# Recurrent mega-kernel: the input product's gates taken in the order g, f, o, with o's copy behind the seeding of g and f, and two ScalarE copies put in separate places

**Profile.** The page is one execution under the profiler, slowest core; times in us unless marked ns, Lnnn a source line. Parts: engine busy times, 40 slices in busy tenths (PEclk is TensorE's granted clock), DMA queues, the critical chain, the costliest instruction groups (busy, mean ns, idle before and its releaser), DMA issues.

```text
span 1662.4 us, 100258 instructions
## 1 busy us (share of the span) xinstructions
PE 1565.5 (94%) x41108; PEld 1310.9 (79%) x41108; DVE 1320.2 (79%) x8596; ACT 1120.1 (67%) x7851; POOL 11.7 (1%) x12
## 2 busy tenths in 40 slices
PE   2699999999999999999999999999999999999998
PEld 1477787888878788887878888788887878888786
DVE  8688887878878787887878778787887878788674
ACT  1267676776767677676767767676676767667674
POOL 2000000000000000000000000000000000000000
PEclk6799999999999999999999999999999999999999
DMA  5000000000000000000000000000000000000000
GB/s 209 7 4 11 4 4 10 4 13 4 14 4 4 13 4 13 4 13 4 4 13 4 13 4 14 4 4 13 4 14 4 14 4 4 10 7 4 7 4 8
DMA packets 9579, 20.98 MB, mean 13 GB/s; under 512 B 1536, under 2 KB 7712, under 8 KB 8864
## 3 DMA queue, kind: packets, MB, share of 16 engines
q1 hardware_dynamic: 9120, 14.58, 2.6%
HBM read 12.48 MB, written 2.10 MB: 9 GB/s over the span
## 4 chain that ended last, share of the span: by engine, by line
PE 80%; ACT 9%; DVE 8%; issue 2%; DMA 0%; SPq 0%; DVEq 0%
PE gates L365 55%; ACT fold L706 5%; PE mm_a L318 3%; PE mm_a L354 3%; PE mm_b L336 3%; DVE state L947 3%; PE mm_a L436 3%; PE mm_b L436 2%; PE mm_b L318 2%; ACT pace L711 2%; PE mm_a L509 2%; DVE turn L966 2%; PE mm_a L286 2%; ACT pace L714 2%; PE mm_b L446 1%
## 5 line engine op out<-in xcount | busy, mean ns | idle before, releaser
L365 PEld LDWEIGHTS gates<-state,wr_h 128*128 128x128 f16 x36864 | 1009.9, 96 | 272.7 <-DVE state L947 253.4
L365 PE MATMUL gates<-state,wr_h 128*128 128x24 f16 x36864 | 1102.5, 174 | 46.0 <-DVE state L947 21.1
L706 ACT ACTIVATE fold<-gates 128x6 f32<-128x6 f32 x2048 | 362.5, 178 | 460.5 <-PE gates L365 441.6
L966 DVE TENSOR_TENSOR_SCAN turn<-fold 128x10 f32<-128x10 f32 x2048 | 370.7, 187 | 230.2 <-ACT fold L706 184.2
L947 DVE SCALAR_TENSOR_TENSOR state<-pace 128x2 f16<-128x2 f32 x2048 | 335.5, 165 | 61.6 <-ACT pace L714 1.0
L714 ACT ACTIVATE pace<-turn 128x2 f32<-128x2 f32 x2048 | 353.8, 173 | 0.4
L711 ACT ACTIVATE pace<-gates 128x2 f32<-128x2 f32 x2048 | 348.9, 171 | 0.0
L955 DVE TENSOR_TENSOR_SCAN state<-pace,state 128x7 f16<-128x7 f32 x2048 | 302.3, 172 | 0.0
L744 ACT ACTIVATE hist<-state 128x8 f16<-128x8 f16 x1024 | 234.6, 229 | 0.3 <-DVE state L955 0.3
L981 DVE COPY fold<-turn 128x4 f32<-128x4 f32 x1024 | 154.9, 151 | 0.0
L446 PE MATMUL mm_b<-w_h,hid_h 128*128 128x256 f16 x768 | 125.5, 275 | 1.2 <-DVE hid_h L1016 1.2
(11 more groups left out here) (166 smaller groups left out, 1085.5 us busy)
## 6 DMA issues: line engine op xcount, KB each, us to landing
w_s<-in_w SPq DMA_DIRECT2D x2, 2048.0 KB, 14.4
xt_s<-in_xt SPq DMA_DIRECT2D x16, 128.0 KB, 3.0
x_s<-in_x SPq DMA_DIRECT2D x16, 128.0 KB, 2.1
out<-y_s SPq DMA_DIRECT2D x16, 128.0 KB, 2.1
wq_s<-in_w_gu SPq DMA_DIRECT2D x3, 384.0 KB, 6.9
wr_s<-in_wr SPq DMA_DIRECT2D x1, 768.0 KB, 8.9
wk_s<-in_wk SPq DMA_DIRECT2D x1, 768.0 KB, 9.7
wq_s<-in_w_down SPq DMA_DIRECT2D x2, 352.0 KB, 9.5
```

The costliest lines, as they stand in the source:

```text
L365: return pe.matmul(sums[:, :, :B], wr_h[:, w, k, g * D + m * P:g * D + (m + 1) * P], state[:, s % 2, part, k, :, 1].unsqueeze(1).to_broadc ...
L706: act.activation(fold[:, m * B:(m + 1) * B].rearrange("p b i q -> p b (i q)")[:, :, 4:7], gates[:, m, col:col + 3 * B].rearrange("p (q b) ...
L966: v.tensor_tensor_scan(turn[:, m, :B * NODE], half[:, :, 0], half[:, :, 1], 0.0, ALU.subtract, ALU.mult).then_inc(c_ready, 1)
```

**Starting point.**

- Time, median of 3 runs: 1662.9 us (1660.53 to 1663.0)
- The profiled execution's own time: 1664.15 us
- Its span: 1662.4 us
- PE busy: 1565.5 us (94%)
- DVE busy: 1320.2 us (79%)
- ACT busy: 1120.1 us (67%)
- Chain that ended last: PE 80%, ACT 9%, DVE 8%, issue 2%
- Granted TensorE clock, mean: 0.969

**Task.**

```python
def L1_cond(x, Wk, Wr, c0, h0):
    x_proj = jnp.einsum('bli,ig->blg', x, Wk)
    def step(carry, xp_t):
        c, h = carry
        gates = xp_t + h @ Wr
        f, o, g = jnp.split(gates, 3, axis=-1)
        sf = jax.nn.sigmoid(f)
        c_new = c * sf + (1.0 - sf) * jnp.tanh(g)
        h_new = jax.nn.sigmoid(o) * jnp.tanh(c_new)
        return ((c_new, h_new), h_new)
    _, hs = jax.lax.scan(step, (c0, h0), jnp.swapaxes(x_proj, 0, 1))
    return jnp.swapaxes(hs, 0, 1)

x = x + ffn_fp4(modulated(x, cond, weight), w_gate, w_up, w_down)
x = x + experts(L1_cond(x, Wk, Wr, cond, cond), router_w, router_b, w1, b1, w2, b2)
```

**Change tried.** The input product of the next chunk is made in the order g, f, o instead of f, o, g. g's and f's products stay at places 51 to 54, now in g, f order; o's, the third, is made at places 60 and 61 where g's was made at 59 and 60, and it waits for the copies of g and f. ACT copies g at places 57 and 58, f at 59 and o at 62, where it copied f at 57, o at 58 and g at 61 and 62. DVE's seeding of g and f for the next chunk waits for the third count less one, and the seeding of o, behind it in the same step, waits for the last count. One piece of the experts' second product moves from place 61 to 59 to make room. Apart from this, ACT's two copies of place 11 (`keep_oq` and `cut_y`) come to stand in two places, `cut_y` at 11 and `keep_oq` at 12, and PE's filling product at place 12 writes `mm_b` behind `cut_y` instead of `mm_a` behind `keep_oq`. At the beginning of the launch the order of the three products and of the copies is changed in the same way.

```diff
--- before.py
+++ after.py
@@ -209,7 +209,7 @@
         h_parts = ((0, 2 * P, range(0, 2)), (2 * P, FF, range(2, KF)))
 
         def xp_bank(n, g):
-            return mm_a[:, D:] if g == 1 else mm_b[:, :D] if g == 2 and n == 0 else mm_a[:, :D]
+            return mm_a[:, D:] if g == 0 else mm_b[:, :D] if g == 1 and n == 0 else mm_a[:, :D]
 
         def rows_of(f):
             return P if f < KF - 1 else FR
@@ -345,9 +345,9 @@
 
             def x_product(n, g, m):
                 bk = xp_bank(n, g)
-                if g == 0 and m == 0:
+                if g == 2 and m == 0:
                     pe.wait_ge(x1_kept, n + 1)
-                elif g == 2 and m == 0 and n:
+                elif g == 1 and m == 0 and n:
 
                     pe.wait_ge(xp_ready, 3 * n + 2)
                 for k in range(KD):
@@ -449,7 +449,7 @@
                     mm.then_inc(y_done, 1)
 
 
-            first_places = (0, 1, 11, *range(13, 24), 32, 40, *range(42, 48), 49, *range(51, 55), 59, 60)
+            first_places = (0, 1, 11, *range(13, 24), 32, 40, *range(42, 48), 49, *range(51, 55), 60, 61)
 
             def layer_one(n, s):
                 if s in (0, 1):
@@ -467,9 +467,9 @@
                 elif s == 49:
                     turn_x1(n)
                 elif 51 <= s < 55:
-                    x_product(n, (s - 51) // 2, (s - 51) % 2)
-                elif s in (59, 60):
-                    x_product(n, 2, s - 59)
+                    x_product(n, 2 - 2 * ((s - 51) // 2), (s - 51) % 2)
+                elif s in (60, 61):
+                    x_product(n, 1, s - 60)
 
             def layer_two(m, s):
                 if s == 12:
@@ -486,8 +486,8 @@
                     first(m, 3, (37, 38, 39, 41).index(s))
                 elif s == 50:
                     out_bias(m)
-                elif 55 <= s < 59 or s > 60:
-                    i = s - 55 if s < 59 else s - 57
+                elif 55 <= s < 60 or s > 61:
+                    i = s - 55 if s < 60 else s - 57
                     second(m, i // GRP, i % GRP)
 
             def layer_two_rest(m, s):
@@ -537,11 +537,13 @@
                         idle(mm_a, 2)
                 elif c == 1 and 2 <= s < 10:
                     idle(mm_b, 2)
-                elif c and s in (10, 12):
-                    if s == 12 and n < CH:
-
-                        pe.wait_ge(oq_kept, n + 1)
+                elif c and s == 10:
                     idle(mm_a, 2)
+                elif c and s == 12:
+                    if m >= 1:
+
+                        pe.wait_ge(y_cut, m)
+                    idle(mm_b, 2)
                 if n < CH:
                     if m >= 0:
                         if s == 17:
@@ -574,9 +576,6 @@
                     elif s == 37:
                         pe.wait_ge(hid_ready, m * NQ + 2)
                     elif s == 12:
-                        if m >= 1:
-
-                            pe.wait_ge(y_cut, m)
                         if m == 0:
                             pe.wait_ge(w_split, len(splits))
                             pe.wait_ge(scaled, 2)
@@ -617,7 +616,7 @@
                 down(0, f)
             turn_x1(0)
             pe.wait_ge(in_wk, 16)
-            for g in range(3):
+            for g in (2, 0, 1):
                 for m in range(KD):
                     x_product(0, g, m)
             for c in range(CH):
@@ -685,7 +684,7 @@
 
                 if m != 1:
 
-                    act.wait_ge(xp_done, 3 * n + max(g + 1, 2))
+                    act.wait_ge(xp_done, 3 * n + (3 if g == 1 else 2))
                 if g == 2:
                     a = act.activation(xp_gf[:, m].rearrange("p t (q b) -> p q b t", b=B)[:, ::2],
                                        xp_bank(n, g)[:, m * P:(m + 1) * P].rearrange("p (b t) -> p b t", b=B).unsqueeze(1)
@@ -757,7 +756,7 @@
             def background(c, s):
                 n, m = c + 1, c - 1
                 if n < CH:
-                    if s == 11:
+                    if s == 12:
                         keep_oq(n)
                     elif s in (17, 21, 24):
                         sigmoid(n, (17, 21, 24).index(s))
@@ -767,12 +766,12 @@
                         keep_hq(n, 1)
                     elif s == 50:
                         keep_x1(n)
-                    elif s == 57:
+                    elif s in (57, 58):
+                        keep_xp(n, 2, s - 57)
+                    elif s == 59:
                         keep_xp(n, 0)
-                    elif s == 58:
+                    elif s == 62:
                         keep_xp(n, 1)
-                    elif s in (61, 62):
-                        keep_xp(n, 2, s - 61)
                 if c == 0:
                     if s in split_places:
                         split_high(split_places.index(s))
@@ -809,10 +808,10 @@
             keep_hq(0, 0)
             keep_hq(0, 1)
             keep_x1(0)
+            keep_xp(0, 2, 0)
+            keep_xp(0, 2, 1)
             keep_xp(0, 0)
             keep_xp(0, 1)
-            keep_xp(0, 2, 0)
-            keep_xp(0, 2, 1)
             for c in range(CH):
                 if c == 1:
                     act.wait_ge(scaled, 2)
@@ -967,7 +966,7 @@
                                          0.0, ALU.subtract, ALU.mult).then_inc(c_ready, 1)
                 if ahead is not None:
                     if ahead == 0:
-                        v.wait_ge(xp_ready, 3 * (c + 2))
+                        v.wait_ge(xp_ready, 3 * (c + 2) - 1)
                     seed_gf(ahead)
                 at = (s + 1) % 2
 
@@ -980,6 +979,8 @@
                 v.wait_ge(c_ready, KD * (st + 1))
                 v.tensor_copy(fold[:, :, 1, 0].rearrange("p (m b) -> p m b", b=B), cells[:, :, :, NODE - 2]).then_inc(u_kept, 1)
                 if ahead is not None:
+                    if ahead == 0:
+                        v.wait_ge(xp_ready, 3 * (c + 2))
                     seed_o(ahead)
 
             def route(m, k):
```

**Predicted.** The prediction took the kernel to be bound by the recurrence, 1.50 us a step. From 1662.9 us it took 12.3 us for the boundaries and 0.4 us for the launch's start, giving about 1650.2 us, range 1647.0 to 1653.5.

**Effect.** Change in run time: -1.2%.

| | before | after |
|---|---|---|
| Time, median of 4 runs each | 1661.95 us (1660.53 to 1663.0) | 1642.06 us (1640.66 to 1643.16) |
| Ratio | | 0.9882, 95% interval 0.9868 to 0.9896 |
| The profiled execution's own time | 1664.15 us | 1643.04 us |
| Its span | 1662.4 us | 1641.3 us |
| DVE's wait for ACT's copies of the input product at the 15 boundaries | 12.6 us | 2.7 us |

What follows compares the result with a forecast made beforehand.

Steps and rivals of the forecast that it cites:

- DVE's wait for the last copy of g: At place 62, g and f seeding ahead of the state's writing waits for ACT; 0.87 us too long at 15 boundaries, removed.
- the ring: The recurrence's chain in each step, PE, ACT, DVE, ACT, DVE; claimed to bound the kernel at 1.50 us from scan to scan.
- the stall's length is the whole gain: At the 15 chunk boundaries, only the wait at place 62 was counted, 15 x (0.87 - 0.05) = 12.3 us, nothing for later steps.
- o's product on PE is held by a few hundredths: After the change, o's copy at place 62 and its seeding may delay PE slightly; 0.05 us charged at each of 15 boundaries.
- The split of place 11: At place 11, claimed to bring nothing: the second copy ends at 587.62, before the next sigmoids start at 587.68.
- The launch's start: Before the recurrence, one copy instead of two behind the third product may return a few tenths; 0.4 us in the sum.

**Why the prediction was wrong.**

The direction was right, and the stall that was forecast to go did go. But 12.7 us were forecast and about 20 us were measured, because a second price of the same stall was not in the sum: TensorE's granted clock fell to half behind the stall, which made the next steps slower.

- **DVE's wait for the last copy of g holds the ring for 0.87 us at each of 15 boundaries, and goes away.** Right. From scan to scan, the step of place 62 lasted 2.37 us before and lasts 1.49 us after; summed over the 15 boundaries of the two traces the difference is 13.1 us. With only this one wait put back into the changed kernel, it took 1661.74 us again, beside 1664.5 us for the kernel before on the same chip, so the wait is the cause of nearly the whole gain.
- **A step behind the stall costs what it cost before, so the stall's length is the whole gain.** This is the step that failed: the sum had no term for what follows a stall. In one chunk PE stood idle for 0.96 us in the stall, ran about 2.6 us more at the full 2.4 GHz, and then its granted clock stood at 0.50, which is 1.2 GHz, for 3.4 us. That stretch fell on places 0 and 1, where PE makes the fp32 modulated product of the next chunk behind the recurrent one (0.99 us and 1.20 us instead of 0.68 us each). The two steps took 1.77 and 2.00 us there instead of 1.49 us. A fall came behind 14 of the 15 boundaries, and the two steps behind all of them summed to 54.7 us before and to 44.8 us after: 9.9 us of gain that the forecast left out. That the stall causes it, and neither the work at the boundary nor the new order, was shown directly. The kernel before with its stall left as it was, but with six idle products on PE inside it, kept the clock at 1.00 and took 8.9 us less than before. The page "TensorE: Matmul & The Clock Gate" of the Trainium skill, Part 1, has the array's clock at one of two levels by how busy PE has lately been, and its section on HAM oscillation tells of a loop that pays for each wait with a slow stretch behind it. The traces agree on the two levels and on the slow stretch behind a wait; where that section ties it to longer idle gaps, here it came behind gaps of only 0.96 us.
- **o's product on PE is held by a few hundredths, 0.05 us at each boundary.** Right in kind, too small. The seeding waited 0.18 us for o's copy, ACT then waited 0.17 us for the o gates, and the step of place 63 lasts 1.64 us where a plain one lasts 1.49 us. Over the 15 boundaries this is 2.1 us (at the first one the step is 1.56 us). The kernel before already paid 0.8 us over plain steps at this place, nearly all of it where the low clock had begun by then (up to 1.60 us), so the net loss is 1.3 us.
- **The split of place 11 brings nothing.** Right. With it undone the kernel took 1643.65 us, ratio 0.9875 (0.986 to 0.989) to the kernel before, against 0.9882 (0.9868 to 0.9896) with it.
- **The launch's start returns 0.4 us.** Not seen. The first scan came at 82.6 us before and at 83.2 us after, 0.6 us later; the run-to-run spread of the times is larger than such a term.

In spans the gain is 13.1 us at place 62 and 9.9 us at places 0 and 1 behind the 15 boundaries, less 1.3 us at place 63. About 0.5 us are lost at the first two steps of the launch, where the changed kernel's clock stood at 0.50 for 3.4 us from 84.6 us on and the other's did not, and about 0.6 us each ahead of the first scan and behind the last. Some 1.2 us of gain are spread thinly over the other steps. That is the 21.1 us between 1662.4 and 1641.3 us.

**What to carry to other kernels.**

A stall of a loop that keeps TensorE busy is to be priced twice: by its length, and by a stretch at half clock that can begin as the stall ends or up to some 3 us later, and that costs more the more matrix work happens to stand there (0.7 to 0.8 us a fall behind place 62, 0.2 us behind place 56). So look at the granted clock and at the steps in the 10 us behind a stall, in short stretches, before the sum is made; the profile page's clock row in 40 slices read 9 tenths from the third slice on in both kernels and hid every fall. And where a stall can't be removed, a few idle products on TensorE inside it can buy back the second price, here about 9 of 23 us.

**What the runs showed of the hardware.**

- The granted clock fell after a gap of PE of only 0.96 us in a stream that was busy otherwise. In the three traces with a stall (the kernel before, the changed kernel with its one wait put back, and the changed kernel with an operation more on DVE at place 56) it fell 34 times, each time between 0.2 us before the end of the gap and 2.8 us after it. With six idle products put into the gap of the kernel before, 0.32 us or less of it were left, and no fall came behind any of the 15 boundaries.
- The same gap does not always bring the fall. With gaps of 0.96 us in the kernel before it came behind 14 of 14 boundaries, and not behind the first, where the gap was 0.86 us. With the one wait put back into the changed kernel it came behind 8 of 14 boundaries with gaps of 0.96 or 0.97 us, and behind the first with its 0.86 us. With the stall at place 56 and gaps of 0.81 or 0.82 us it came in 11 of 14 chunks, and not in the first with its 0.71 us. What decides it in a single case was not settled.
- A fall cost 9.9 / 14 = 0.71 us in the kernel before and (51.7 - 44.8) / 9 = 0.77 us with the wait put back, with the same work behind it. Behind place 56, where steps of 1.49 us grew to 1.60 us, it cost 2.3 / 11 = 0.21 us.
